# Half-step score banks, a fourth ring bank and one explicit order for all engines in a two-layer cross-attention kernel

## What was changed

Scores go to three banks in turn, one half step (a lane) in each, and each half has its own exponential of 512 columns; the half n waits for the exponential of half n-3. The bank that comes free becomes a fourth ring bank. The prologue's projections use three banks for four. `PATTERN` is written anew with capital and further letters that say for every engine where its copies, joins, placements, inversions, divisions and norms stand. The denominators' gather and spread move from GpSimd's DMA queue to the sync engine's. The last two steps' values leave the pattern; they are issued at the end as before.

```diff
-START_BANKS = 4
+SCORE_BANKS = 3
-RING = 3
+RING = 4
 PATTERN = (
-    "bttaut abtt bapu battpt abtp tbtatptpmg tbatp abttp",
+    "ttbau btta Atutba btaAtp PbtpAAtaT ttpabgm pbapM pbtatttp",
...
-    "tbatpww ttbtap tabw ttptab tbpta tbapm tabtp ttbatpp",
+    "twtbatpw tbtatpc ttbawtw tbatLpp PtbtaTpt batpmt btap tbtatp",
...
 )
-ABS_STEPS = (2, 3, 4, 5)
-QUANT_STEPS = [6, 12, 18, 24]
-RES_STEP = 14
+QUANT_STEPS = [5, 13, 21, 29]
+RES_STEP = 18
-COPY_O = 1
-PLACE_ATTN = 3
-INVERT = 4
-SPREAD = 4
-DIVIDE = 7
-INVERT_DIRECT = [4, 5]
-DIVIDE_DIRECT = 3
-STATS, STANDARD = (7, 11), (8, 12)
-SPLIT_X1 = 14
-SPLIT_Q1 = 16
-PLACE_MAX = 3
...
+             "P": [("join", G, 0) for G in range(1, GROUPS)],
+             "T": [("join", G, 1) for G in range(1, GROUPS)],
+             "c": [("copy_o", G) for G in range(GROUPS - 1)],
+             "L": [("place_attn", G) for G in range(GROUPS - 1)],
+             "M": [("place_max", G) for G in range(1, GROUPS)],
+             "i": [("invert", u, c, qb) for u, c in CHUNKS for qb in (range(QB) if (u, c) in DIRECT else (None,))],
+             "J": [("gather", u, c) for u, c in CHUNKS if (u, c) not in DIRECT],
+             "K": [("spread", u, c) for u, c in CHUNKS if (u, c) not in DIRECT],
+             "d": [("divide", u, c) for u, c in CHUNKS],
+             "A": [("sum_abs", n, m) for n, m in enumerate((K, V, Q, O))],
+             "S": [("stats", n) for n in range(4)],
+             "R": [("root", n) for n in range(4)],
+             "N": [("standard", n) for n in range(4)],
...
+HALVES = [item[1:] for s in range(STEPS) for item in PLAN[s] if item[0] == "scores"]
+HALF_NUMBER = {half: n for n, half in enumerate(HALVES)}
...
-        ps = es.enter_context(nc.psum_tensor("ps", [P, 2, 2, BANK], F32))
+        ps = es.enter_context(nc.psum_tensor("ps", [P, SCORE_BANKS, BANK], F32))
...
             # scores(s, i), TensorE
-                    pe.wait_ge(probs_ready, s - 1)
+                    pe.wait_ge(probs_ready, n - SCORE_BANKS + 1)
...
-                    mm = nc.tensor.matmul(ps[:, s % 2, i, HQ * j:HQ * j + HQ],
+                    mm = nc.tensor.matmul(ps[:, n % SCORE_BANKS, HQ * j:HQ * j + HQ],
...
             # values(s)
-                pe.wait_ge(probs_ready, s + 1)
+                pe.wait_ge(probs_ready, LANES * (s + 1))
...
             # ScalarE
-            for s in range(STEPS):
-                act.wait_ge(scores_full, LANES * (s + 1))
+            def exponential(s, i):
+                n = HALF_NUMBER[s, i]
+                act.wait_ge(scores_full, n + 1)
                 if s >= PROBS:
                     act.wait_ge(pv_done, s - PROBS + 1)
-                nc.scalar.activation(probs[:, s % PROBS, :], ps[:, s % 2].rearrange("p i n -> p (i n)"), ACT.Exp,
+                nc.scalar.activation(probs[:, s % PROBS, BANK * i:BANK * i + BANK], ps[:, n % SCORE_BANKS, :], ACT.Exp,
                                      scale=SCALE).then_inc(probs_ready, 1)
...
             # SyncE, from GpSimd
+            def gather_dens(u, c):
+                groups = placed_groups(u, c)
+                sp.wait_ge(dens_inverted, INVERTED[u, c])
+                sp.dma_start(dens_row[0:GH * groups, c, :].rearrange("h (b i) -> h b i", b=DUP),
+                             dens_part[0:GH * DH * groups, c, :]).then_inc(dens_gathered, 16)
+
+            def spread_dens(u, c):
+                groups = placed_groups(u, c)
+                sp.wait_ge(dens_gathered, 16 * SPREADS[u, c])
+                sp.dma_start(dens[0:GH * DH * groups, c, :],
+                             dens_row[0:GH * groups, c, :].unsqueeze(1).to_broadcast([GH * groups, DH, HQ])
+                             ).then_inc(dens_spread[SPREADS[u, c] % 2], 16)
```

More of the change, by code:

```diff
@@ L92 @@
-DIRECT = ((0, 1), (1, 1))
-INVERT = 4
-SPREAD = 4
-DIVIDE = 7
-INVERT_DIRECT = [4, 5]
-DIVIDE_DIRECT = 3
-STATS, STANDARD = (7, 11), (8, 12)
-SPLIT_X1 = 14
-SPLIT_Q1 = 16
-PLACE_MAX = 3
-JOIN_AFTER = [1, 2]
-JOINED_AT_ONCE = (0, 7, 11, 15)
+    "ttbau btta Atutba btaAtp PbtpAAtaT ttpabgm pbapM pbtatttp",
+    "bttap cbta atkkb tabttLp ttbtPTappktt btapmk abpM tttab",
+    "tbpa Lbpact ttpbatkkhk tbttaPpt btTakiJ pdptbtappMKm bta tbta",
+    "tpttbap bttaptc tabtp ttbap PtLTbtap btapm attbp btaMtpt",
@@ new lines @@
+    "tbap tbttLatc ptbtap tbaip Pbtiapd btMTtapoo tRmbaStp btap",
+    "tabN LtbttRptcap tbtatpS ab ptPbtaTpN tbtappmx xabtMpX tttabqq",
+    "bYapt bctpttatpZp ba btttapwt PbtLTwtJa bampwKiM tbatpwd ttptab",
+    "twtbatpw tbtatpc ttbawtw tbatLpp PtbtaTpt batpmt btap tbtatp",
+    "bttMap tatbptc bLat tbtiap pbaPTpdti btMamo tapb btatopSRpt",
+    "baN atbct tptatpb ttaSbR PtapbtNTp tttLbapxx Xabpm tMtbtapqq",
+    "tabZYp tbtappct btttap ab LhtPbtTdptaiJ tbatpmpt batpMt Kbatpt",
+    "tabp bttacp btatp tbtaLp tbPtTapt btapm tbtapt Mbta",
@@ L106 @@
+    "pttbap tbtapc tbtLtap tabip PtTbtap bttapm btatJMdp tbKattp",
+    "ttbap btapct bta ttpbaL ootPtbaTtp pbap mbttatp pttbap",
+    "bttat btacpMLtt bapt btPTap bMpiaJ bmpa baKp abp",
+    "dbap ibca pab pbaLp baJ pabpK dabpp ba",
+)
+QUANT_STEPS = [5, 13, 21, 29]
+RES_STEP = 18
+ADD_STEPS = [27, 29, 88, 91]
+DIRECT = ((0, 1), (1, 1))
 CHUNKS = [(u, c) for u in range(UNITS) for c in range(NC)]
@@ L143, in plan_items @@
              "b": [("scores", s, 1) for s in range(STEPS)],
-             "p": [("values", s) for s in range(STEPS)],
+             "p": [("values", s) for s in range(STEPS - TAIL_VALUES)],
              "u": [("v", 0, kb) for kb in range(V0_AHEAD, KB)],
              "g": [("gam",)],
+             "P": [("join", G, 0) for G in range(1, GROUPS)],
+             "T": [("join", G, 1) for G in range(1, GROUPS)],
              "m": [("maxT", G) for G in range(1, GROUPS)],
@@ L152, in plan_items @@
              "x": [("xnT", u, c) for u in range(2) for c in range(NC)],
-             "q": [("q1", u, c) for u in range(2) for c in range(NC)]}
+             "q": [("q1", u, c) for u in range(2) for c in range(NC)],
+             "c": [("copy_o", G) for G in range(GROUPS - 1)],
[9 more added lines that the diff above has]
+             "N": [("standard", n) for n in range(4)],
+             "X": [("split_x1", half) for half in range(2)],
+             "Y": [("split_q1", half) for half in range(2)],
+             "Z": [("clear", half) for half in range(2)]}
     taken = {kind: iter(items) for kind, items in kinds.items()}
@@ L157, in plan_items @@
     plan[STEPS] = [("dens",)] + [("o", UNITS - 1, qb) for qb in range(QB)]
+    for kind, items in taken.items():
+        left = list(items)
+        if left:
+            raise ValueError(f"not in the order: {left[0]}")
     return plan
 PLAN = plan_items()
-WORK = [item for s in range(-1, STEPS + 1) for item in PLAN[s] if item[0] not in ("scores", "values")]
+PE_KINDS = ("max", "maxT", "k", "q0", "sk", "sq", "q1", "v", "gam", "bo", "o", "xnT", "dens")
+WORK = [item for s in range(-1, STEPS + 1) for item in PLAN[s] if item[0] in PE_KINDS]
+HALVES = [item[1:] for s in range(STEPS) for item in PLAN[s] if item[0] == "scores"]
+HALF_NUMBER = {half: n for n, half in enumerate(HALVES)}
 STEP_OF = {item: s for s in range(-1, STEPS + 1) for item in PLAN[s]}
 NUMBER = {item: n for n, item in enumerate(WORK)}
-START_ITEMS = [item for item in PLAN[-1] if item[0] not in ("max", "maxT")]
-TILE_ITEMS = [item for item in WORK if item[0] == "max"]
+START_ITEMS = [item for item in PLAN[-1] if item[0] not in ("max", "maxT", "join")]
 RING_ITEMS = [item for item in WORK if item not in START_ITEMS and item[0] != "dens" and item[:2] != ("o", UNITS - 1)]
@@ L171 @@
 RING_NUMBER = {item: n for n, item in enumerate(RING_ITEMS)}
-TILE_NUMBER = {item: n for n, item in enumerate(TILE_ITEMS)}
 BY_SCALAR = {item: n for n, item in enumerate([x for x in WORK if x[0] in BY_SCALAR_KINDS])}
 BY_VECTOR = {item: n for n, item in enumerate([x for x in WORK if x[0] in BY_VECTOR_KINDS])}
-NORM_STEP = {KB * NG * (u + 1): u for u in range(2)}
 def build_program():
@@ L261, in build_program @@
         ln0 = bcast_rows[:, NL:2 * NL, :]
-        last_values = ps[P - GH * DH:P, 0, 0, 0:HQ]
+        last_values = ring[P - GH * DH:P, RING - 1, 0:HQ]
         raw_ctx = probs[:, 0:KH, :].rearrange("p k (c n) -> p k c n", c=NC)
@@ L322, in build_program @@
         dens_gathered = sem("dens_gathered")
-        dens_spread = sem("dens_spread")
+        dens_spread = [sem(f"dens_spread{n}") for n in range(2)]
         attn_ready = sem("attn_ready")
@@ L535, in _ @@
                         stack_k(1, g)
-                for end, half in NORM_STEP.items():
-                    if s == end + SPLIT_Q1:
-                        stack_q(sp, 1 + half, 1)
+                for item in PLAN[s]:
+                    if item[0] == "place_max":
+                        place_max(sp, item[1])
+                    elif item[0] == "place_attn":
+                        place_attn(item[1])
+                    elif item[0] == "gather":
+                        gather_dens(item[1], item[2])
```

(126 more changed lines are left out.)

28 lines of the change are left out of this document (4 added, 24 removed).

## What the kernel has to compute

```python
# x (8, 512, 256), ctx_1024 (8, 1024, 256); 16 heads of 16
# layer 0
Q, K, V = heads(x @ Wq.T + bq), heads(ctx @ Wk.T + bk), heads(ctx @ Wv.T + bv)
attn = softmax(Q @ K.T / 4)                      # (B, H, 512, 1024)
x = layernorm(attn @ V @ W_o.T + b_o + x) * ln_gamma + ln_beta
# layer 1: weights bit-quantised to {-1, 0, 1} * mean|W|, layernorm first
xn = layernorm(x) * ln_gamma + ln_beta
q, k, v = xn @ bq(Wq).T + bq, ctx @ bq(Wk).T + bk, ctx @ bq(Wv).T + bv
x = x + softmax(q @ k.T / 4) @ v @ bq(Wo).T + bo
```

## Baseline

| what | value |
|---|---|
| time, median of 3 runs | 279.36 us (277.83 to 279.66) |
| the profiled execution's own time | 280.49 us |
| its span on the slowest core (core 5) | 278.9 us; the eight cores span 271.2 to 278.9 |
| granted TensorE clock, mean of core 5 | 0.928 (core 4, the shortest: 0.966) |
| busy: TensorE, weight loads, VectorE, ScalarE, GpSimd | 256.0, 151.0, 196.7, 174.2, 91.5 us |
| chain that ended last, by engine | PE 76%, DMA 6%, issue 5%, DVE 5%, ACT 4%, POOL 2% |
| scores, max tiles, values on TensorE (busy) | 86.3, 97.1, 82.5 us |

### Profiler output for the unedited kernel

How to read it: one execution, slowest core, us unless ns; L and a number is a source line. 1 busy time by engine, 2 the same in 40 slices (tenths; PEclk the granted TensorE clock), 3 DMA queues, 4 the chain that set the end, 5 groups by cost and what they waited for, 6 DMA issues and landing times.

```text
span 278.9 us, 7069 instructions; the slowest of 8 cores (271.2 to 278.9 us)
## 1 busy us (share of the span) xinstructions
PE 256.0 (92%) x2106; PEld 151.0 (54%) x2106; DVE 196.7 (71%) x371; ACT 174.2 (62%) x234; POOL 91.5 (33%) x105
## 2 busy tenths in 40 slices
PE   7788989999999998889999999979999996999893
PEld 7654656556656565435566555546455553555441
DVE  4565677886868899865956898866699985596004
ACT  2443135977877765865787775864477774379660
POOL 8180497087842585430211001520214002000221
PEclk9976899999999999977999999995899998699898
DMA  6684036600837400000301000000301001010211
GB/s 137 212 229 93 0 115 153 189 4 14 226 89 162 110 21 1 4 14 4 124 10 32 5 21 1 14 6 4 124 11 23 4 16 20 2 49 14 30 13 38
DMA packets 9534, 16.28 MB, mean 58 GB/s; under 512 B 2544, under 2 KB 5852, under 8 KB 9500
## 3 DMA queue, kind: packets, MB, share of 16 engines
q1 hardware_dynamic: 7760, 12.37, 16.9%
q0 software_dynamic: 1296, 2.41, 4.2%
q10 hardware_dynamic: 444, 1.06, 1.2%
HBM read 4.79 MB, written 0.52 MB: 19 GB/s over the span
## 4 chain that ended last, share of the span: by engine, by line
PE 76%; DMA 6%; issue 5%; DVE 5%; ACT 4%; POOL 2%; ACTq 0%; DVEq 0%; POOLq 0%
PE po L736 23%; PE ring L615 21%; PE ps L713 13%; PE ps L574 6%; PE ring L582 5%; DMA late<-w_qkv 4%; PE ring L592 3%; DVE negmax L951 2%; PE ring L623 2%; DMA dens<-strip 2%; PE ps L650 1%; DMA strip<-dens_part 1%; POOL y L1213 1%; ACT probs L895 1%; PE ring L680 1%
## 5 line engine op out<-in xcount | busy, mean ns | idle before, releaser
L951 DVE TENSOR_REDUCE negmax<-ring 128x1 f32<-128x512 f32 x256 | 162.7, 684 | 40.0 <-PE ring L615 39.6
L895 ACT ACTIVATE probs<-ps 128x1024 f32<-128x1024 f32 x128 | 129.4, 1024 | 49.6 <-PE ps L713 48.6
L615 PE MATMUL ring<-k_stack,q_stack 64*128 64x512 f32 x256 | 97.1, 472 | 5.6 <-DVE negmax L951 2.2
L713 PE MATMUL ps<-q_stack,k_stack 64*128 64x256 f32 x512 | 86.3, 315 | 1.6 <-ACT probs L895 1.2
L713 PEld LDWEIGHTS ps<-q_stack,k_stack 64*128 64x128 f32 x512 | 61.5, 193 | 17.7 <-issue 15.6
L615 PEld LDWEIGHTS ring<-k_stack,q_stack 64*128 64x128 f32 x256 | 44.0, 191 | 46.6 <-issue 43.3
L736 PE MATMUL po<-probs,vx 128*32 128x256 f32 x768 | 62.4, 409 | 0.0
L736 PEld LDWEIGHTS po<-probs,vx 128*32 128x32 f32 x768 | 16.7, 110 | 18.4 <-issue 11.1
L1146 POOL TENSOR_TENSOR attn<-attn,dens 128x128 f32<-128x128 f32 (+1 forms) x16 | 7.0, 452 | 44.7 <-DMA dens<-strip 24.2
L736 PE MATMUL po<-probs,k_split 128*32 128x256 f32 x256 | 20.1, 407 | 1.0 <-ACT o_raw L861 1.0
L1132 POOL DMA_DIRECT2D strip<-dens_part x6 | 3.9, 656 | 47.7 <-DVE dens_part L989 47.7
(11 more groups left out here) (119 smaller groups left out, 228.7 us busy)
## 6 DMA issues: line engine op xcount, KB each, us to landing
k_stack<-k_split SPq DMA_DIRECT2D x12, 256.0 KB, 4.5
k_stack<-k_split_next SPq DMA_DIRECT2D x9, 256.0 KB, 4.9
q_stack<-q_split SPq DMA_DIRECT2D x9, 128.0 KB, 2.4
attn<-o_raw SPq DMA_DIRECT2D x15, 64.0 KB, 2.0
q_stack<-q_split_next POOLq DMA_DIRECT2D x3, 256.0 KB, 2.7
q_stack<-q_split POOLq DMA_DIRECT2D x6, 128.0 KB, 2.8
dens<-strip POOLq DMA_DIRECT2D x5, 128.0 KB, 4.2
probs<-ctxT SPq DMA_DIRECT2D x1, 512.0 KB, 6.3
```

Source lines behind the costliest of these rows:

```text
L615: mm = nc.tensor.matmul(dst, q_stack[lane, 2 * g + j, at:at + P], k_stack[l][lane, 2 * g + j, BANK * kh:BANK * kh + BANK], start=True, sto ...
L713: mm = nc.tensor.matmul(ps[:, s % 2, i, HQ * j:HQ * j + HQ], k_stack[l][lane, 2 * g + j, P * kb:P * kb + P], q_stack[lane, 2 * g + j, HQ * ...
L895: nc.scalar.activation(probs[:, s % PROBS, :], ps[:, s % 2].rearrange("p i n -> p (i n)"), ACT.Exp, scale=SCALE).then_inc(probs_ready, 1)
L951: nc.vector.tensor_reduce(negmax[:, G % 2, qb, i, j, kh:kh + 1], src, AX.X, ALU.max, negate=True).then_inc(vector_emptied, 1)
```

## Measured

Some executions fall in a slower state of the chip and are left out of the ratios: with the new order on the old banks 282.18 and 283.41 us remain of four runs, with the ring of three 288.80 us alone, so that its ratio goes by the median of all four.

What follows compares the result with a forecast made beforehand. TensorE and VectorE were taken to bound the kernel together from about 40 us to the end. The sum was 279.4 - 9 (ring) + 2 (ScalarE) + 1 (prologue) - 1.5 (queue) = 271.9 us; forecast 272 us, range 263 to 281.

Steps and rivals of the forecast that it cites:

- VectorE's idle time: Before VectorE's 256 reductions: a fourth ring bank and the explicit order take about a quarter of 40 us idle, 9 us gained.
- ScalarE's extra work: In the exponentials: 256 halves cost 150 us against 131 for 128 wholes, 19 us more, mostly absorbed; 2 us charged.
- The prologue with three banks: In the prologue: its projections have three banks where there were four, 1 us lost.
- The queue: In the denominators' chain: their two DMAs (2.90 and 4.19 us) land sooner on the sync queue, 1.5 us gained.
- The wait before the output projection: Before TensorE's output projection: only 2.5 us of waiting for the divided rows, beside the queue's gain of 1.5 us.
- The rival: Dense stretches: TensorE waits for ScalarE, with 19 us more work, and order items are misplaced: 285 us; slower by over 1%: 0.18.

## Afterwards

### Why the forecast of 272 us was near, and which of its steps missed

The forecast said 272 us, faster by 2.6%, because a fourth ring bank and a new order would take away a quarter of VectorE's waiting. It measured 269.52 us, a ratio of 0.964. That the sum came within 2.4 us is in part luck: the prologue's term had the wrong sign, the queue's the wrong mechanism, and the clock, which goes with about 3.7 us of the gain, was in no term.

**The main cause.** The fourth ring bank, with an order that uses it. TensorE writes max tiles into the ring, VectorE reduces them at 683 ns each, and each waits for the other when the ring is empty or full. Taking the fourth bank away from the changed kernel, all else left, made it 1.03 to 1.04 times the kernel before instead of 0.964 (288.80 us for 269.5 us), spread over nearly all stages and at an unchanged mean clock. Under the old order the same bank (with one score bank fewer) was worth 2.0%: 0.996 with three and half exponentials, 0.976 with four. There 3.2 of the 5.3 us of mean span lie in one stage, between the copies of groups 8 and 9, where TensorE's clock fell on all cores with three banks and on half of them, and less, with four. The new order and the move of the two DMAs, on the old banks, were slower than before, 1.011; on the new banks they brought a further 1.2%, from 0.976 to 0.964 (4.7 us of mean span). An order written for a deeper buffer is a loss on the shallower one. The forecast put its 9 us down to bank and order together and did not see that the order gains only with the deeper ring.

**VectorE's idle time: right in kind, a little too large in size.** The forecast took 9 us off the 39.6 us for which VectorE stood idle before its reductions. Mean of the eight cores: 38.8 us before, 31.5 us after, 7.3 us less. With the fourth ring bank taken away from the changed kernel it is 43.6 us.

**ScalarE's extra work: mis-sized as work, near as a price.** The forecast added one fixed cost per instruction and got 19 us more work for 256 exponentials of 512 columns than for 128 of 1024, and charged 2 us of it to the end. The duration was right (597 ns measured, 587 estimated) but not the sum: back to back, two of 512 columns take 1.09 us where one of 1024 takes 1.02, and the engine's time grew from 129.4 to 138.3 us, 8.9 us. The extra instructions cost nothing in time: with half exponentials in four banks, all else as before, the kernel took 0.996 of the time before. What does cost is that the changed kernel has three banks for them. Under the old order the last two stages took 18.3 us together with four score banks and 21.4 us with three; under the new order they took 19.1 us on the old banks and 20.1 us after. So the charge of 2 us was near, by 1 to 3 us, for the number of banks and not for the work. The slope between the two durations, (1024 - 597) / 512, is 0.834 ns a column. The Trainium skill, page "ScalarE: Activation LUTs", section "Step-by-step: what each stage is for", gives 0.833 ns an element for every function; the trace agrees.

**The prologue with three banks: wrong sign.** The forecast took 1 us as lost. The first copy of the values' result comes at 59.9 us before (mean of the eight cores), at 57.9 us with the banks alone changed, and at 56.6 us after. With a ring of three under the new order it is 60.7 us. The prologue's max tiles use the ring too, and the fourth bank gave them more than the projections lost. Part of it is the clock: three cores after keep it full up to this copy, which comes at 53.7 to 54.5 us there and at 57.5 to 58.9 us on the other five.

**The queue: near in size, wrong in mechanism.** The forecast gave 1.5 us for a spread that lands sooner on the sync queue. In the stage where TensorE had waited for it, it does not land sooner: from its issue to the division that uses it are 4.32 us on GpSimd's queue before (231.33 to 235.65) and 4.63 us on the sync queue after (223.64 to 228.27), and from the inverted denominators to that division 8.6 us in both. With the two DMAs put back on GpSimd's queue, the changed kernel took 272.24 us, 2.7 us more than with them on the sync queue (2 us by the mean span of the cores, and the intervals of the ratios overlap). There the 128 KB spread and the 8 KB placing of the next group's maxima left at the same time on different queues, and TensorE waited 1.5 to 1.8 us for the maxima on all eight cores. In the one queue, the maxima stood ahead of the spread and no core waited at this place. At an earlier place the one queue has the spread 0.77 us ahead of the maxima, and there TensorE waited 1.1 to 1.2 us for them on all eight cores, which it did not with the two DMAs put back. The Trainium skill, page "DMA: Bandwidth & Descriptors", section "Issuing engines are not separate DMA queues", says that DMAs of all engines end on the same 16 DMA engines and interleave; the late landing of the small DMA agrees with it. The Trainium skill, page "DMA: Bandwidth & Descriptors", section "Latency and other measured facts", has a first byte after about 0.6 us for the sync engine's path and about 1 us for GpSimd's; in the landing of this spread no such difference shows.

**The wait before the output projection: counted without its echo.** The forecast saw 2.5 us of waiting for the divided rows. Behind that wait the granted clock was 0.53 and 0.61 for two stretches of 4 us, and the whole stage took 16.2 to 17.7 us, against 11.0 us after. This single stage holds 6 us of the gain; with only the banks changed it still took 15.5 to 17.8 us. In that kernel all cores waited for the rows but only four lost clock behind it, and this stage and the next together took 27.3 us on the others, 28.8 us on these four, against 29.4 us before and 23.9 us after. So of the 5.5 us of these two stages the wait is 2 to 3 us and the fall of the clock about 2; the rest is the order's. Moving only these projections two steps later in the kernel with only the banks changed shortened the stage to 12.9 us and gave the time back in the next one, in part because the projections now stand there, in part because the clock fell again on four cores (0.72 in a stretch of 5 us on one, behind two stops of 0.6 us). The gain there belongs to the order as a whole, not to one item of it.

**The rival** said that ScalarE with more work and fewer banks ahead would hold TensorE up, with misplaced items in the order besides, 285 us. TensorE's waits for an exponential before its scores did grow (1.2 us before, 3.7 after, 9.7 with the banks alone under the old order, each on its slowest core), and the kernel was faster all the same. What remains of this rival is the 1 to 3 us of the last two stages.

**The clock's share.** The eight cores of one execution run the same instructions, and the clock granted to them differs. Over 18 executions of the kernel before, 0.01 of mean clock goes with 1.8 us of span (a straight line through the cores). The mean clock rose from 0.9484 over these to 0.9687 after, which by that line is 3.7 us of the 9.8 us by which the mean span fell (274.35 to 264.56 us). It is an estimate, and the clock is as much a result of fewer stops as a cause of time. The clock alone does not carry the gain: with the new order on the old banks it was 0.975, higher than after, and the mean span 279.4 us.

**What stays open.** Which items of the new order bring its 1.2%, whether the queue or the moment of the spread matters, and why the fourth bank spares the clock in the stage of groups 8 to 9 were not settled.

### What to carry to other kernels

When two busy engines meet in a ring of buffers, try depth and order together: the same order was a loss on three banks and a gain on four, and the order measured alone would have misled. Buy the bank where it costs least; here half-size score banks freed one, and the price was 1 to 3 us in the last two stages. Price a stop of TensorE by the whole stage around it and the one behind it, with the granted clock beside them, and compare cores that lost the clock with cores that kept it. Look at what else is in flight when a small DMA is on the critical path, in the same queue too.

### What the runs showed of the hardware

- Two exponentials of 512 columns back to back took 1.09 us although each is recorded with 597 ns; one of 1024 columns took 1.02 us. About 0.1 us of the fixed part overlaps with the neighbour.
- A stop of TensorE of 1.8 us, with few matmuls around it, was followed by a stretch of 4 us at a granted clock of 0.50, and one of 2.35 us by 0.53 and 0.61 (the lower level, 1.2 of 2.4 GHz, for most of the time). It does not always follow: behind the same stop of 1.5 to 1.8 us three of eight cores kept the full clock, and behind one of 2.1 to 3.3 us four of eight. The cores that lost it took 2.5 and 1.5 us more over the two stages around the stop.
- An 8 KB DMA on the sync queue, issued 0.03 us before a 128 KB one on GpSimd's queue, was waited for until 4.3 us after its issue; one issued 0.77 us behind a 128 KB one in the same queue, until 4.0 us after.
